# Deferred loads and clearings, keys placed in six transfers, and dummy products in TensorE's pauses, in an eight-core transformer stack

## The edit

Layer 0's placing of the keys becomes two transfers for each part, six in all instead of eight, because the blocks of the mid part now lie side by side (the query blocks are laid out to match); four of the six are issued by ScalarE's queue or SyncE's, by turns, for high and mid (m = 1 on ScalarE's), the low part's two by SyncE. The loads of `wa1`, `wo0`, `rows`, `wrouter`, `b2`, `wa2` and the experts' weights wait for the first scores' product, the loads of `mask2`, `mask2T`, `keep`, `wa3`, `wa4`, `wconv` for the first exponentials of tile 1. VectorE clears 12 of the 16 planes of the first key buffer (8 before), GpSimd the other 4, and GpSimd's 16 planes of the second buffer wait for the first row maxima; the ones beside the values are written in two strided operations instead of five full ones; the mask operations on GpSimd wait for exponentials. The warm-up is 8 products of 512 columns on a tile of VectorE's own, and wherever the list scheduler foresees a pause of TensorE over 0.8 us and finds a free bank, `int((pause - 0.25) / 0.216)` unread products of 512 columns are put in. Assumed durations and the priorities `LEAD` are new, so the order of steps changes all along the kernel.

```diff
-Q_MID, Q_LO, Q_HI = (0, 2), (2, 3), (3, 6)
-K_HI, K_MID, K_LO = (1, 4), (0, 4), (5, 6)
+Q_LO, Q_HI, Q_MID = (0,), (1, 3, 5), (2, 4)
+K_HI, K_MID, K_LO = (0, 3), (3, 5), (5, 6)
...
+DVE_WIDE = 12
+BEGIN = 0.75
+PAUSE, SPARE, FILL_US = 0.8, 0.25, 0.216
...
+LATER = {**{name: ("scores", 0, 0, 0) for name in ("wa1", "wo0", "rows", "wrouter", "b2", "wa2")},
+         **{name: ("exps", 0, 1, 0) for name in ("mask2", "mask2T", "keep", "wa3", "wa4", "wconv")}}
...
+        self.fill(order, places, emptied, begun, ended)
         return order, places, emptied, begun, ended
+    def fill(self, order, places, emptied, begun, ended):
+        stays = {b: [] for b in range(BANKS)}
+        left = {}
+        for step in self.us:
+            if self.empties[step]:
+                left.setdefault(self.empties[step], []).append(step)
+        for step in order["pe"]:
+            for tenant, _ in self.takes[step]:
+                for b in places[tenant]:
+                    stays[b].append((begun[step], max(ended[x] + self.lag[x] for x in left[tenant]), left[tenant]))
+        pe, last = [], None
+        for step in order["pe"]:
+            if last is None:
+                pe.append(step)
+                last = ended[step] if step[0] == "warm" else None
+                continue
+            pause = begun[step] - last
+            n = int((pause - SPARE) / FILL_US)
+            if pause > PAUSE and n:
+                for b in range(BANKS):
+                    past = [x for x in stays[b] if x[0] < begun[step]]
+                    if all(x[1] <= last for x in past):
+                        name = ("fill", len(pe))
+                        places[name] = [b]
+                        emptied[name] = [x for stay in past[-1:] for x in stay[2] if ENGINE[x[0]] != "pe"]
+                        self.many[name] = n
+                        begun[name], ended[name] = last, last + n * FILL_US
+                        pe.append(name)
+                        break
+            pe.append(step)
+            last = ended[step]
+        order["pe"] = pe
...
+def placing(a, part, m):
+    return "k_place_act" if a == 0 and m and part < 2 else "k_place"
...
-    for name in ("wo0", "wa1", "rows", "wrouter", "wa2", "mask2", "mask2T", "keep", "b2", "wa3", "wa4", "wconv"):
-        add(("load", name), ("k_place", 0, 2), us=0.08, lag=4.0)
...
+    for name, step in LATER.items():
+        add(("load", name), step, us=0.47, lag=8.0)
...
+    add(("warm_data",), us=0.25, rank=90.0)
+    add(("warm",), ("warm_data",), us=3.4, takes=[("warm",)], empties=("warm",), rank=60.0)
...
+    for i in range(DVE_WIDE):
+        add(("wide_d", i), us=0.27, rank=20.0)
+    for i in range(DVE_WIDE, 32):
+        add(("wide", i), ("maxima", 0, 0, 0) if i >= 16 else None, us=0.27, rank=20.0 if i < 16 else 0.0)
...
+    add(("stairs",), ("exps", 0, 0, 0), us=1.6)
     for t in range(NT):
-        add(("unseen", t, 0), load("mask2"), us=0.75)
-        add(("unseen", t, 1), load("mask2T"), us=0.75)
+        add(("unseen", t, 0), load("mask2"), ("exps", 1, 0, 0), us=0.8)
+        add(("unseen", t, 1), load("mask2T"), ("exps", 1, 0, 0), us=0.8)
...
-        add(("expert", i), ("k_place", 0, 2), ("expert", i - 2) if i >= 2 else None,
-            ("down", old // NE, 1, unit_of(old // NE, old % NE, last_chunk(old // NE))) if old >= 0 else None, us=0.08, lag=6.0, rank=0.0)
-    add(("warm",), ("identity_b",), us=2.6, takes=[("warm",)], empties=("warm",), rank=60.0)
+        add(("expert", i), ("expert", i - 2) if i >= 2 else None,
+            ("down", old // NE, 1, unit_of(old // NE, old % NE, last_chunk(old // NE))) if old >= 0 else None,
+            ("scores", 0, 0, 0) if i < 2 else None, us=0.5, lag=5.5)
...
-            add(("k_store", a, part), (name, a), us=0.08, lag=1.8)
-            add(("k_place", a, part), ("k_store", a, part), us=0.08 * (4 if part == 1 else 2), lag=3.6)
-            if a < 2:
-                steps.after["k_place", a, part] += [("wide_d" if i < 8 else "wide", i) for i in range(16 * a, 16 * a + 16)]
-            else:
-                steps.after["k_place", a, part].append(("scores_t", a - 2, 1, NP - 1))
+            add(("k_store", a, part), (name, a), us=0.42, lag=1.75)
+            for m in range(2):
+                add((placing(a, part, m), a, part, m), ("k_store", a, part), *(cleared(a) if a < 2 else [("scores_t", a - 2, 1, NP - 1)]),
+                    us=0.85, lag=2.8)
...
+        CLEARED = [("wide", 15), ("wide", 31)]
+        def place_keys(eng, a, part, m):
+            eng.wait_ge(*signals.stored(a, part))
+            if a >= 2:
+                eng.wait_ge(*done("scores_t", a - 2, 1, NP - 1))
+            elif part == 0:
+                eng.wait_ge(*done(*CLEARED[a]))
+                if a == 0:
+                    eng.wait_ge(*done("wide_d", DVE_WIDE - 1))
+            x, y = (K_HI, K_MID, K_LO)[part]
+            src = k_parts[a, part, m * HALF:(m + 1) * HALF, :].rearrange("(d p) n -> d p n", p=NP)
+            o = KOPS[HALF * m + DH * x:HALF * m + DH * y, a % 2, m::2, :]
+            eng.dma_start(o, src.unsqueeze(0).to_broadcast([y - x, DH, NP, SK]) if y - x > 1 else src)\
+               .then_inc(signals.handle("k_place", a), 16)
...
+                if name in LATER:
+                    sp.wait_ge(*done(*LATER[name]))
...
-                first, end = (K_HI, K_MID, K_LO)[part]
-                blocks = [(first, end)] if part != 1 else [(0, 1), (4, 5)]
-                for m in range(2):
-                    src = k_parts[a, part, m * HALF:(m + 1) * HALF, :].rearrange("(d p) n -> d p n", p=NP)
-                    for x, y in blocks:
-                        r = HALF * m + DH * x
-                        o = KOPS[r:r + DH * (y - x), a % 2, m::2, :]
-                        sp.dma_start(o, src.unsqueeze(0).to_broadcast([y - x, DH, NP, SK]) if y - x > 1 else src)\
-                          .then_inc(signals.handle("k_place", a), 16)
...
         def wide(eng, kind, i):
+            if i >= 16:
+                eng.wait_ge(*done("maxima", 0, 0, 0))
...
+                elif what == "values":
+                    values = V[:, :, :, :].rearrange("p a k c -> p (a k) c")
+                    pool.memset(values[:, :, 9 * HEADS:VW], 1.0)
+                    x = values[:, :, DH:9 * HEADS:DH + 1]
...
+            def k_place_act(a, part, m):
+                place_keys(act, a, part, m)
...
+            def unread(n, *tenant):
+                for _ in range(n):
+                    pe.matmul(bank(*tenant), WARM[:, 0:P], WARM[:, :], start=True, stop=True)
             def warm():
-                pe.wait_ge(*done("identity_b"))
+                pe.wait_ge(*done("warm_data"))
                 room("warm")
-                for _ in range(24):
-                    pe.matmul(bank("warm")[:, 0:P], IDB[:, :], IDB[:, :], start=True, stop=True)
+                unread(8, "warm")
+            def fill(i):
+                room("fill", i)
+                unread(steps.many["fill", i], "fill", i)
```

More of the change, by code:

```diff
@@ L136 @@
 ON = {
-    "pe": "warm keys values turn project query_rows scores shift_rows scores_t sums rows cols out forward_turn route up down "
+    "pe": "warm fill keys values turn project query_rows scores shift_rows scores_t sums rows cols out forward_turn route up down "
           "gates_turn gates_bias conv_turn conv own_keys own_key_rows own_values own_back",
-    "act": "act_load loaded kept high placed_a shifted exps summed c_kept forward_kept act gates_kept k_high k_mid v_kept table "
+    "act": "act_load k_place_act loaded kept high placed_a shifted exps summed c_kept forward_kept act gates_kept k_high k_mid v_kept table "
            "padded convolved own_k_high own_k_copied_a own_v_kept",
-    "dve": "wide_d root_scale stats scale rest mid low placed_v maxima recip divide added scaled inputs gates h weigh second k_rest k_masked "
+    "dve": "warm_data wide_d root_scale stats scale rest mid low placed_v maxima recip divide added scaled inputs gates h weigh second k_rest k_masked "
            "k_low mask_row specials spread own_part own own_k_rest own_k_mid own_k_low own_k_copied_v own_rows left left_own affine done",
@@ L151 @@
 LEAD = {
[L152 to L157, removed]
+        "divide": 43.0, ("down", 0, 1): -1.6, ("down", 1, 0): -3.8, ("down", 1, 1): -35.0, ("down", 3, 0): -9.1, "exps": -33.5,
+        "forward_turn": 5.0, "inputs": 2.2, "k_rest": 4.7, ("maxima", 0, 1): -5.3, ("maxima", 2, 1): -7.8, "maxima": -24.9,
+        "out": 12.8, ("project", 1, 0): -3.2, ("project", 2, 0): 14.0, ("project", 4, 0): -34.5, ("query_rows", 1, 0): -1.8,
+        ("query_rows", 3, 1): 44.8, "recip": -3.0, "scaled": 3.7, ("scores", 0, 0): 2.8, ("scores_t", 0, 0): 3.6,
+        ("scores_t", 1, 0): 6.4, ("scores_t", 2, 1): 5.7, ("scores_t", 3, 1): 39.1, "shift_rows": 12.3, ("sums", 0, 0): -11.8,
+        ("sums", 1, 1): 9.1, ("sums", 3, 1): -11.8, ("up", 0, 0): -15.5, ("up", 1, 0): -4.8, ("up", 2, 0): -10.9,
 }
@@ L165, in __init__ @@
```

(87 more changed lines are left out.)

57 lines of the change are left out of this document (27 added, 30 removed).

## The computation

```python
x = x + _L0_xattn_ref(_layernorm(x), ctx_1024, mask, Wq, Wk, Wv, Wo)
x = x + _L0_ffn_ref(_layernorm(x), ...)
...                                          # layers 1, 2, 3

def _L0_xattn_ref(q_in, mem, mem_mask, Wq, Wk, Wv, Wo):   # 16 heads of 8
    q, k, v = split_heads(q_in @ Wq.T), split_heads(mem @ Wk.T), split_heads(mem @ Wv.T)
    scores = jnp.einsum('bhqd,bhkd->bhqk', q, k) / sqrt(8)
    scores = jnp.where(mem_mask, scores, -jnp.inf)
    attn = jax.nn.softmax(scores, axis=-1)
    out = jnp.einsum('bhqk,bhkd->bhqd', attn, v)
    return merge_heads(out) @ Wo.T

def _L0_ffn_ref(x, ...):                     # 8 experts, 2 of them weighted above zero for each row
    gates = top2(softmax(_ln(x) @ router_w.T + router_b))
    ys = [gelu(_ln(x) @ W1.T + B1) @ W2.T + B2 for each expert]
    return jnp.einsum('te,etd->td', gates, ys)
```

## The kernel as it stood

| | |
|---|---|
| median of 3 runs | 318.22 us (317.58 to 319.64) |
| the profiled execution | 318.12 us, span of its slowest core 316.3 us |
| spans of the 8 cores | 308.4 to 316.3 us, granted clock 0.908 to 0.965 |
| busy | PE 84%, PEld 70%, DVE 62%, ACT 51%, POOL 19% |
| PE busy in 0 to 20 us / 20 to 28 / 28 to 44 / 44 to 60 | 8.2 / 1.8 / 11.8 / 12.6 us |
| PE busy in 60 to 120 / 120 to 200 / 200 to 260 / 260 to 316 | 59.2 / 78.9 / 56.5 / 38.1 us |
| first product of the first experts | 72.50 us |

### One profiled run, no edit

The page is one execution under the profiler, slowest core; times in us unless marked ns, Lnnn a source line. Parts: engine busy times, 40 slices in busy tenths (PEclk is TensorE's granted clock), DMA queues, the critical chain, the costliest instruction groups (busy, mean ns, idle before and its releaser), DMA issues.

```text
span 316.3 us, 8162 instructions; the slowest of 8 cores (308.4 to 316.3 us)
## 1 busy us (share of the span) xinstructions
PE 267.3 (84%) x3116; PEld 220.2 (70%) x3116; DVE 197.2 (62%) x612; ACT 162.6 (51%) x323; POOL 60.5 (19%) x140
## 2 busy tenths in 40 slices
PE   2464596999999999999999999999789994783994
PEld 1341264689999866899998667899657774562993
DVE  4853494848655889445699684577888623652123
ACT  1230064997666756843235757633347871552462
POOL 6910165012210101301301101414000001010200
PEclk9755597999999999999999999999969997877599
DMA  3138762649417720031036200000750000000000
GB/s 81 53 91 215 175 209 60 162 96 287 116 35 230 242 56 2 2 71 33 0 120 231 87 0 3 2 3 2 236 162 3 2 4 0 0 3 0 2 0 8
DMA packets 13127, 24.42 MB, mean 77 GB/s; under 512 B 2033, under 2 KB 8226, under 8 KB 13090
## 3 DMA queue, kind: packets, MB, share of 16 engines
q1 hardware_dynamic: 12802, 23.78, 26.7%
q10 hardware_dynamic: 288, 0.13, 0.2%
HBM read 22.10 MB, written 1.64 MB: 75 GB/s over the span
## 4 chain that ended last, share of the span: by engine, by line
PE 66%; issue 8%; DVE 8%; DMA 7%; ACT 4%; POOL 3%; SPq 3%; POOLq 0%; DVEq 0%; ACTq 0%
PE PS L1501 16%; PE PS L1512 10%; PE PS L1449 10%; PE PS L1429 9%; PE PS L1403 7%; DMA M2T<-in_mask2T 4%; PE PS L1376 3%; DVE NM L1117 2%; PE PS L1425 2%; ACT PT L943 2%; DVE XN L1084 2%; SPq L703 2%; DMA CTX<-in_ctxT 2%; DMA k_parts<-KPARTS 1%; PE PS L1458 1%
## 5 line engine op out<-in xcount | busy, mean ns | idle before, releaser
L943 ACT ACTIVATE PT<-PS 128x1024 f32<-128x1024 f32 (+2 forms) x72 | 65.5, 944 | 16.2 <-PE PS L1429 12.2
L1117 DVE TENSOR_REDUCE NM<-PS 128x1 f32<-128x512 f32 (+1 forms) x96 | 55.9, 637 | 17.5 <-PE PS L1403 17.1
L1403 PE MATMUL PS<-KOPS,QOP 113*128 113x512 bf16 (+1 forms) x144 | 47.9, 404 | 7.5 <-DMA KOPS<-k_parts 6.5
L1501 PE MATMUL PS<-XNT,W 128*128 128x128 f32 (+1 forms) x384 | 52.2, 285 | 0.5 <-ACT XNT L896 0.5
L1512 PE MATMUL PS<-W,H 128*128 128x128 f32 (+1 forms) x352 | 50.8, 280 | 0.2 <-DVE H L1221 0.2
L1501 PEld LDWEIGHTS PS<-XNT,W 128*128 128x128 f32 (+1 forms) x384 | 48.1, 195 | 1.2 <-issue 1.1
L1512 PEld LDWEIGHTS PS<-W,H 128*128 128x128 f32 (+1 forms) x352 | 45.7, 193 | 1.5 <-DVE H L1221 0.4
L1429 PEld LDWEIGHTS PS<-QOP,KOPS 117*128 117x128 bf16 x544 | 36.0, 103 | 13.5 <-issue 2.7
L1429 PE MATMUL PS<-QOP,KOPS 117*128 117x128 bf16 (+3 forms) x544 | 42.8, 226 | 1.0 <-ACT PT L943 0.9
L1449 PE MATMUL PS<-PT,V 128*32 128x128 f32 (+3 forms) x1088 | 35.5, 271 | 1.2 <-ACT PT L943 1.2
L967 ACT ACTIVATE H<-PS,C 128x128 f32<-128x128 f32 x96 | 28.6, 370 | 15.2 <-PE PS L1501 8.0
(11 more groups left out here) (185 smaller groups left out, 337.1 us busy)
## 6 DMA issues: line engine op xcount, KB each, us to landing
W<-in_we SPq DMA_DIRECT2D x16, 512.0 KB, 5.3
W<-in_we SPq DMA_DIRECT2D x8, 544.0 KB, 4.4
W<-in_we SPq DMA_DIRECT2D x8, 384.0 KB, 3.6
k_parts<-KPARTS SPq DMA_DIRECT2D x12, 128.0 KB, 5.6
KOPS<-k_parts SPq DMA_DIRECT2D x8, 192.0 KB
KOPS<-k_parts SPq DMA_DIRECT2D x24, 64.0 KB
WA<-in_wattn SPq DMA_DIRECT2D x4, 256.0 KB, 10.9
R<-in_rows SPq DMA_DIRECT2D x1, 648.0 KB, 8.7
```

Source lines behind the costliest of these rows:

```text
L943: act.activation(o, x, ACT.Exp, scale=SCALE).then_inc(*ends("exps"))
L1117: dve.tensor_reduce(m, x, AX.X, ALU.max).then_inc(*ends("maxima"))
L1403: pe.matmul(bank("scores", a, t, h)[:, 0:n], QOP[0:MASKED, h // 2, tile(t)], KOPS[0:MASKED, a % 2, h, 0:n], start=True, stop=True).then_in ...
L1501: ins = pe.matmul(o[0:z, tile(2 * i + j)], W[:, wslot(l, e), w:w + z], x, start=True, stop=True)
```

## A guess before measuring

The prediction took TensorE to bound the kernel once fed, from about 50 us to 226 us. Its sum was 318.2 - 11 (front) - 3 (end) = 304 us, with a range of 296 to 312 us.

## Timing with the edit

New time over old: 0.9621, so faster.

| | before | after |
|---|---|---|
| median | 318.53 us (317.58 to 319.64, 4 runs) | 306.36 us (305.84 to 307.39, 4 runs) |
| ratio, 95% interval | | 0.9621 [0.9578, 0.9663] |
| the profiled execution, span of its slowest core | 318.12 us, 316.3 us | 306.73 us, 304.9 us |
| spans of the cores, granted clock | 308.4 to 316.3 us, 0.908 to 0.965 | 300.0 to 304.9 us, 0.958 to 0.970 |

The kernel became 12.2 us faster, within the range of 296 to 312 us. Some executions run with one die at a lower clock and some per cent longer (in one execution 336.2 to 339.6 us at 0.86 to 0.87, the other die 314.8 to 323.3 us at 0.93 to 0.96), and the medians and ratios here leave them out, which leaves three of four runs for the kernel without dummies in its pauses and one of four for the kernel with the old priorities.

A forecast was written before the change was run, and what follows sets the result against it.

The forecast's parts named there:

- 11 us at the front: From the start to the first experts: 9 us earlier first scores and 2 us of TensorE's waits behind them, 11 us saved.
- 3 us at the end: Last fifth: full clock would need about 7 us less; dummy products in foreseen pauses were counted as saving 3 us.
- 2 us behind the first scores: TensorE's waits of 3.93 us for layer 1's weights and 3.00 us for maxima both go; counted as 2 us.
- 9 us ahead of the first scores: At the start: first scores at 19.5 us instead of 28.30, from shorter normalising and faster placing of the keys.
- Its first half: Ahead of the first scores: clearings moved behind the first maxima shorten the first tile's normalising, about 4 us saved.
- Its second half: Ahead of the first scores: six transfers on two queues for storing and placing keys give back another 4 to 5 us.
- The full middle: Where TensorE is fed: nothing expected but what a new order brings, a microsecond or two either way.
- The forecast way to the other side: Deferred weights late for layer 1's keys and first experts, half-clock dummies delaying real products: about 321 us; chance of slower 0.03.

## Review

### Why the prediction came true, and where its steps missed

The forecast was 304 us, made of 11 us at the front and 3 us at the end; 306.4 was measured. The total is right, and in part by luck: 9 of the 11 us were placed ahead of the first scores and 2 behind them, where in the mean of the eight cores 0.1 us came ahead of them and 8.6 behind. The two misses nearly cancel.

**The largest gain of the measured outcome is the order behind the first scores; the second cause is the dummy products.** From the first scores to the first exponentials the kernel before took 13.6 us and the kernel after 8.1; from there to the first experts 28.7 and 25.5: 8.6 us, of 10.2 that the mean core won in all. The changed kernel without the dummy products in TensorE's pauses took 308.5 us in the mean core instead of 302.4, and 315.78 us (median of three runs) instead of 306.36. The two add up to more than 10.2 us because the stretch from the first experts to the last stage became longer: against the kernel before by 3.8 us without the dummies and by 2.3 us with them.

Before, GpSimd's copies of layer 1's weights and TensorE's product for layer 1's keys stood in their engines' orders ahead of layer 0's maxima and scores, and the scheduler had assumed that load 4 us after issue. Both engines waited for it, GpSimd until 36.19 us and TensorE until 36.23, as the timeline of before has it:

```profile
36.19 0.41 POOL L814 COPY WQ<-WA 128x128 f32<-128x128 f32 x1 [19.37 <-DMA WA<-in_wattn]
...
37.20 0.20 POOL L840 CAST HQ<-NM 128x8 bf16<-128x8 f32 x1
...
38.92 1.52 PE L1351 MATMUL PS<-WA,CTX 128*128 128x128 f32 x8
...
40.71 0.39 PE L1376 MATMUL PS<-IDB,HQ 128*128 128x128 bf16 x4
```

The maxima of the first eight heads, done by about 34 us, were passed on by GpSimd only at 37.20 us and, behind layer 1's keys and values, by TensorE at 40.71; the first exponentials came at 43.09. The kernel before with nothing but a later assumed arrival (14 us instead of 4) and the mask operations put further back did the first step in 8.0 us, with all loads issued as before and no dummy products. The step is therefore shown to be order, not bandwidth; how it divides between the two engines is not shown. The 3.1 us of the second step are not shown in the same way: that run gave 0.5 of them.

**2 us behind the first scores: 8.6 was measured.** The prediction had seen TensorE's wait of 3.93 us for layer 1's weights and its 3.00 us behind GpSimd's masks, and counted 2 us for them, because VectorE's maxima would pace the rest anyway. That discount was the mis-sized term: maxima pace the heads (nine took VectorE 5.47 us without a pause, their scores TensorE 4.00), but the chain from the eighth maximum to the first exponential hung on steps of layer 1 that waited for a load. GpSimd's wait for it, of which some 3 us held finished maxima back, the prediction did not read.

**9 us ahead of the first scores: this step failed, 0.1 us was measured.** Its first half, less work ahead of the transfers, held in part: the normalising that took 4.38 us beside GpSimd's clearings takes 0.59 us for both tiles, and the last store of a key part is issued at about 10 us instead of 17.72. On four of the eight cores there was little to win by it, 0.34 to 1.00 us of normalising before, and one of these still began its first scores at 28.30 us. Its second half, another 4 to 5 us from six transfers on two queues, did not come, and the merging in it has the wrong sign. The placing transfers were all issued by 15.5 us instead of 23.8, but the last landed at 27.6: the transfers took the whole gain. Merging the mid part's four transfers into two made them slower: with 8 as the outermost size of every block 0.55 of 16 engines work (8.8), at 92 GB/s, and at the end of the changed kernel's placing, with 2, only 0.13 (2.1), at 46 GB/s. With the mid part alone put back into single blocks, the first scores came 3.3 us earlier, at 23.8 us, and the kernel took 303.54 us (one run) instead of 306.36; with all blocks single they came at 23.5 us and it took 303.04. So the merging gave back 3.3 to 3.6 us. The other 5 us of the forecast are missing with single blocks too, where the placing ran at 92 GB/s; what holds it there is open. At the end of the placing the busy share is 0.13, 0.21 and 0.55 of 16 engines in the three kernels whose smallest outermost size is 2, 3 and 8; what ties the number of engines to the shape is not shown beyond these three.

**The end, 3 us: the mechanism held, the size was low.** From the second turn ahead of the convolution to the end the mean core took 52.2 us before and 48.4 after. Without the dummy products the changed kernel took 52.9 us there, at a granted clock of 0.50 in two stretches where it has 0.73 and 1.00 with them, and 1.5 us more in the stage ahead. With the dummy products alone, the kernel before took 48.2 us there, and 313.91 us in all (ratio 0.9891 [0.984, 0.9942]). The clock records of both kernels have two levels, 0.50 and 1.00; a value between them is the mean of a stretch. In both kernels it fell to 0.50 at TensorE's pauses ahead of the last experts, in 290 to 294 us before and in 280 to 281 after. In the kernel after, 12 dummy products of 3.86 us in all filled the longest pause, the clock rose during them, and the experts' first eight products took 1.13 us at 1.00; behind an empty pause of 2.92 us they took 2.05 us at 0.50. In 6 us 52 products fit where 27 did. That the dummies keep the clock up is shown by this, 0.50 against 1.00 in the same work; how long a pause may last before it falls is not.

**The full middle: "a microsecond or two either way".** It cost 2.3 us. A new order can cost far more: with the old table of priorities in the changed kernel, this stretch took 202.5 us instead of 193.2 and the kernel 323.36 us (one run), slower than before; in the kernel before, with the late arrivals assumed but its priorities kept, it took 202.8 instead of 190.8 and the kernel 323.25 us. So the new priorities are not a detail of the change: without them its whole gain and more is lost. The prediction named no way in which the order alone costs that much.

The forecast way to the other side, late weights that hold TensorE up, did not occur in the changed kernel. Something like it did in the version with the old priorities: VectorE waited 9.19 us for a mask that the change defers, and TensorE stood 7.92 us meanwhile.

### What to carry to other kernels

In a kernel whose order is fixed ahead, a step that needs a late load holds up what stands behind it on its engine (GpSimd 19.37 us and TensorE 3.93 us in the kernel before, VectorE 9.19 us with the old priorities): look for the longest waits on loads on every engine, not only the bottleneck's, and ask what stands behind them. An earlier start is worth only what the order behind it can use, so priorities have to be set anew with it. Fewer transfers need not be faster: merged to an outermost size of 2 they moved 46 GB/s at the end, in single blocks of 8 they moved 92, and the first scores came 3.6 us earlier. Unread products in foreseen pauses paid 4.0 us with the old order and 4.5 with the new one in the last stage, where dense work follows the pause: eight products in 1.13 us instead of 2.05. One core's row can mislead: the 4.38 us of normalising stood on half of the cores only.

### What the runs showed that was not expected

- Placing keys from DRAM with about 2 engines moved 46 GB/s, with 3.4 engines 72, with 8.8 engines 92: each engine's share fell from 22 to 10.5 GB/s, and the rate stayed at 92 to 94 GB/s, so something besides the number of engines holds it there. Its cause stays open.
- TensorE's first products took half speed though the record has a granted clock of 1.00: in the kernel before, layer 0's key product took 2.07 us in a stretch recorded at 1.00 (6 to 8 us). Layer 1's took 2.05 us at a recorded 0.50, and layer 2's 1.02 us at 1.00:

```profile
6.05 2.07 PE L1344 MATMUL PS<-CTX,WA 128*128 128x512 f32 x2 [6.05 <-DMA CTX<-in_ctxT]
...
41.15 1.02 PE L1344 MATMUL PS<-CTX,WA 128*128 128x512 f32 x2
```

- Placing transfers that were all issued 8 us earlier brought nothing at all, because the last one took as much longer to land; in the chain of waits one piece of 13.53 us tells it, in the busy shares nothing does.
